# Convolution taps in the outer loop, and two layernorm scalars on ScalarE

### Which function is being tuned?

```python
x = x + 0.5 * ffn(layernorm(x))          # ffn: x @ (W + lora).T + b
x = x + attn(layernorm(x))
x = x + 0.5 * ffn(layernorm(x))

def _layernorm(x, axis=-1, eps=1e-5):
    m = jnp.mean(x, axis=axis, keepdims=True)
    v = jnp.var(x, axis=axis, keepdims=True)
    return (x - m) / jnp.sqrt(v + eps)

def _short_conv(u, w):                   # K = 4 taps along time
    Tn, Kn = (u.shape[1], w.shape[1])
    up = jnp.pad(u, ((0, 0), (Kn - 1, 0), (0, 0)))
    return sum((w[:, j] * up[:, j:j + Tn, :] for j in range(Kn)))

# attn: H, HKV, D = 16, 4, 64
q = _short_conv(x @ Wq.T, cwq); k = _short_conv(x @ Wk.T, cwk); v = _short_conv(x @ Wv.T, cwv)
q = _l2norm(q); k = _l2norm(k)           # t * rsqrt(sum(t * t) + 1e-12)
# gated delta rule over time with gates beta, gk; then RMS norm, gate silu(x @ Wgate.T), Wproj
```

### Which lines change?

The two scalar multiplications of the layernorm, the mean and the negated mean square, go from DVE to ACT, as a copy with a scale read from two new columns of `cpool`. In the convolution, the tap index j becomes the outer loop: all 14 blocks get tap 0, then all get tap 1, and so on. The operations, their operands and their number stay as they were.

```diff
-    cp = np.zeros((128, 8), np.float32)
+    cp = np.zeros((128, 12), np.float32)
...
+    cp[:, 8] = 1.0 / 1024; cp[:, 9] = -1.0 / 1024
...
-            S.op("dve", lambda v: v.tensor_scalar_mul(
-                out=stats[:, 2:3], in0=stats[:, 0:1], scalar1=1.0 / 1024),
-                reads=(buf("st0"),), writes=(buf("st2"),), label=f"ln_mean_{tag}")
-            S.op("dve", lambda v: v.tensor_scalar_mul(
-                out=stats[:, 3:4], in0=stats[:, 1:2], scalar1=-1.0 / 1024),
-                reads=(buf("st1"),), writes=(buf("st3"),), label=f"ln_msq_{tag}")
+            S.op("act", lambda a: a.activation(
+                out=stats[:, 2:3], in_=stats[:, 0:1], func=Act.Copy, scale=cpool[:, 8:9]),
+                reads=(buf("st0"), buf("cpool")), writes=(buf("st2"),), label=f"ln_mean_{tag}")
+            S.op("act", lambda a: a.activation(
+                out=stats[:, 3:4], in_=stats[:, 1:2], func=Act.Copy, scale=cpool[:, 9:10]),
+                reads=(buf("st1"), buf("cpool")), writes=(buf("st3"),), label=f"ln_msq_{tag}")
...
-            for name, raw_sb, raw_b, fm_sb, fm_b, _, _, nmb, _, cwo in PROJ:
-                for mb in range(nmb):
-                    S.op("dve", lambda v, raw_sb=raw_sb, fm_sb=fm_sb, mb=mb, cwo=cwo: v.tensor_scalar_mul(
...
-                    for j in range(1, 4):
-                        S.op("dve", lambda v, raw_sb=raw_sb, fm_sb=fm_sb, mb=mb, j=j, cwo=cwo: v.scalar_tensor_tensor(
...
+            for j in range(4):
+                for name, raw_sb, raw_b, fm_sb, fm_b, _, _, nmb, _, cwo in PROJ:
+                    for mb in range(nmb):
+                        if j == 0:
+                            S.op("dve", lambda v, raw_sb=raw_sb, fm_sb=fm_sb, mb=mb, cwo=cwo: v.tensor_scalar_mul(
...
+                        else:
+                            S.op("dve", lambda v, raw_sb=raw_sb, fm_sb=fm_sb, mb=mb, j=j, cwo=cwo: v.scalar_tensor_tensor(
...
```

More of the change, by code:

```diff
@@ L271, in build_program @@
                  ("trsel", [96, 32]), ("idenF4", [4, 4]),
-                 ("cpool", [128, 8])]:
+                 ("cpool", [128, 12])]:
         din(n, s)
@@ L322, in build_program @@
         selkd = sb("selkd_s", [128, 16], BF16)
-        cpool = sb("cpool_s", [128, 8], F32)
+        cpool = sb("cpool_s", [128, 12], F32)
         fones = sb("fones_s", [128, 128], F32)
@@ new lines, in build_program @@
+            for j in range(4):
[3 more added lines that the diff above has]
+                            S.op("dve", lambda v, raw_sb=raw_sb, fm_sb=fm_sb, mb=mb, cwo=cwo: v.tensor_scalar_mul(
+                                out=fm_sb[:, mb * SEG:(mb + 1) * SEG],
+                                in0=raw_sb[:, mb * PAD: mb * PAD + SEG],
+                                scalar1=cw[:, cwo + mb * 4: cwo + mb * 4 + 1]),
+                                reads=(buf(raw_b), buf("cw")), writes=(buf(fm_b),),
+                                label=f"conv_{name}_{seg}_{mb}_0")
+                        else:
+                            S.op("dve", lambda v, raw_sb=raw_sb, fm_sb=fm_sb, mb=mb, j=j, cwo=cwo: v.scalar_tensor_tensor(
+                                out=fm_sb[:, mb * SEG:(mb + 1) * SEG],
+                                in0=raw_sb[:, mb * PAD + j: mb * PAD + j + SEG],
+                                scalar=cw[:, cwo + mb * 4 + j: cwo + mb * 4 + j + 1],
+                                in1=fm_sb[:, mb * SEG:(mb + 1) * SEG],
+                                op0=Alu.mult, op1=Alu.add),
+                                reads=(buf(raw_b), buf("cw"), buf(fm_b)), writes=(buf(fm_b),),
+                                label=f"conv_{name}_{seg}_{mb}_{j}")
```

### What does the profiler show before the change?

The page is one execution under the profiler, slowest core; times in us unless marked ns, Lnnn a source line. Parts: engine busy times, 40 slices in busy tenths (PEclk is TensorE's granted clock), DMA queues, the critical chain, the costliest instruction groups (busy, mean ns, idle before and its releaser), DMA issues.

```text
span 10487.9 us, 83267 instructions; the slowest of 8 cores (10475.7 to 10487.9 us)
## 1 busy us (share of the span) xinstructions
PE 4444.1 (42%) x21684; PEld 1887.1 (18%) x21684; DVE 3409.8 (33%) x7918; ACT 2802.8 (27%) x7170; POOL 18.9 (0%) x29
## 2 busy tenths in 40 slices
PE   2444444444434444344443444444444444444444
PEld 0111211112111121111211111121111211112111
DVE  2333333332233322333233333323323333332332
ACT  0322223222232222223222232222222223222232
POOL 0000000000000000000000000000000000000000
PEclk8656565565655656556565565656656566565655
DMA  3000000000000000000000000000000000000000
GB/s 74 1 1 16 1 16 1 0 16 1 16 0 17 0 1 16 1 16 0 1 16 1 16 0 1 16 1 16 1 1 16 1 16 1 1 16 1 8 1 9
DMA packets 28771, 87.47 MB, mean 8 GB/s; under 512 B 5354, under 2 KB 7659, under 8 KB 28318
## 3 DMA queue, kind: packets, MB, share of 16 engines
q0 software_dynamic: 14016, 39.65, 1.2%
q1 hardware_dynamic: 14302, 42.49, 1.2%
HBM read 54.67 MB, written 33.55 MB: 8 GB/s over the span
## 4 chain that ended last, share of the span: by engine, by line
PE 37%; DVE 26%; ACT 18%; issue 13%; DVEq 3%; ACTq 2%; DMA 1%; POOL 0%; SPq 0%; POOLq 0%
PE psA L634 5%; PE psF L565 4%; PE psF L847 4%; PE psH L544 3%; DVE ogbuf L834 3%; DVE qfm L701 3%; PE psG L565 3%; DVE obuf L1156 2%; PE psB L1046 2%; ACT hf L550 2%; DVE stats L510 2%; ACT Mpow L981 2%; DVEq L133 2%; PE psC L1010 2%; DVE psB L1052 2%
## 5 line engine op out<-in xcount | busy, mean ns | idle before, releaser
L544 PE MATMUL psH<-iden,hseg 128*128 128x128 bf16 x1536 | 224.6, 301 | 1326.8 <-DVE hseg L534 1075.7
L1052 DVE SCALAR_TENSOR_TENSOR psB<-psB,colpk,maskA_s 128x512 f32<-128x512 f32 x256 | 194.3, 759 | 1668.4 <-PE psB L1046 1668.4
L565 PE MATMUL psF<-wfT,hf 128*128 128x512 bf16 x1024 | 449.0, 618 | 113.6 <-ACT hf L550 113.6
L505 ACT ACTIVATE sqbuf<-xseg 128x1024 bf16<-128x1024 f32 x192 | 202.2, 1053 | 1083.5 <-DVE xseg L576 845.0
L1156 DVE SCALAR_TENSOR_TENSOR obuf<-ointer,colpk,psE 128x64 f32<-128x64 f32 x1024 | 287.1, 280 | 596.3 <-ACT ointer L1150 520.4
L847 PE MATMUL psF<-wpT_s,hf 128*128 128x512 bf16 x1024 | 413.3, 576 | 117.5 <-DVE xseg L853 60.6
L550 ACT ACTIVATE hf<-psH 128x512 bf16<-128x512 f32 x384 | 229.3, 597 | 803.2 <-PE psH L544 803.2
L544 PEld LDWEIGHTS psH<-iden,hseg 128*128 128x128 bf16 x1536 | 133.4, 127 | 1429.2 <-issue 1429.2
L576 DVE TENSOR_TENSOR xseg<-xseg,psF 128x512 f32<-128x512 f32 x128 | 88.0, 687 | 915.2 <-PE psF L571 900.1
L981 ACT ACTIVATE Mpow<-psC 128x256 bf16<-128x256 f32 x640 | 244.3, 382 | 501.8 <-PE psG L970 233.4
L1058 ACT ACTIVATE decb<-psB 128x512 bf16<-128x512 f32 x256 | 152.9, 597 | 694.7 <-DVE psB L1052 694.7
(11 more groups left out here) (212 smaller groups left out, 9561.8 us busy)
## 6 DMA issues: line engine op xcount, KB each, us to landing
xseg<-x SPq DMA_DIRECT2D x16, 2048.0 KB
out<-xseg POOLq DMA_DIRECT2D x16, 2048.0 KB, 7.8
xseg<-ffn_WT SPq DMA_DIRECT2D x8, 512.0 KB
xseg<-wpT SPq DMA_DIRECT2D x8, 512.0 KB
wqT_s<-wqT POOLq DMA_DIRECT2D x1, 2048.0 KB, 17.2
wgT_s<-wgT POOLq DMA_DIRECT2D x1, 2048.0 KB, 15.8
wkT_s<-wkT POOLq DMA_DIRECT2D x1, 1024.0 KB, 9.7
wvT_s<-wvT POOLq DMA_DIRECT2D x1, 512.0 KB, 5.6
```

Of the source, the lines that this page charges most:

```text
L544: S.op("pe", lambda t_, cb=cb, b=b: t_.matmul(out=psH[:, b * 128:(b + 1) * 128], lhsT=src_sb[:, cb * 128:(cb + 1) * 128], rhs=iden[:, :], ...
L565: S.op("pe", lambda t_, cb=cb, nh=nh, pp=pp: t_.matmul(out=pp[:, 0:512], lhsT=hf[:, cb * 128:(cb + 1) * 128], rhs=wfT[:, cb * 1024 + nh * ...
L1052: S.op("dve", lambda v: v.scalar_tensor_tensor(out=psB[:, 0:512], in0=psB[:, 0:512], scalar=colpk[:, 28 + hk:29 + hk], in1=maskA[:, :], op ...
```

### How long did it take before?

| | before |
|---|---|
| time, median of 3 | 10500.23 us (10489.64 to 10520.59) |
| profiled execution, its own time | 10489.49 us |
| span of the profiled core | 10487.9 us, 83267 instructions |
| mean granted TensorE clock, die 0 and die 1 | 0.597 and 0.598 of full speed |
| PE busy | 4444.1 us (42%) |
| DVE busy | 3409.8 us (33%), 7918 instructions |
| ACT busy | 2802.8 us (27%), 7170 instructions |
| chain that ended last | PE 37%; DVE 26%; ACT 18%; issue 13% |

### What was expected?

The prediction took a chain of waits across DVE, ACT and PE, set by the end of q, as the bound. Some 180 us for the convolution and about 15 for the layernorm, on 10500, gave 10695 us, between 10655 and 10740.

### What happened to the run time?

New time over old: 1.0204, so slower.

| | before | after |
|---|---|---|
| time, median | 10495.5 us (8 runs, 10486.6 to 10520.6) | 10713.5 us (8 runs, 10704.3 to 10738.1) |
| ratio | | 1.0204, 95% interval 1.0192 to 1.0217 |
| span, mean of the eight cores | 10483.0 us | 10691.8 us |

The account below looks back on a forecast made before the run.

Parts of the forecast that it names:

- the convolution's term: In the convolution, q ends after 34.9 us instead of 23.7: 11.2 us later in each of 16 segments, some 180 us.
- The layernorm's term: In the layernorm, the mean is free; the mean square's trip to ACT costs 0 to 0.1 us more, 192 times, about 15 us.

### Why was the prediction right?

The prediction said 10695 us, between 10655 and 10740; the kernel took 10713.5.

**Main cause.** The kernel lost its time because the squares of q on ACT, from which a chain over PE and ACT leads to the next DVE operation, wait for the last write to q. With the tap loop outermost this write comes after 50 instead of 32 DVE operations. The convolution stage grew from 399.5 to 580.0 us in 16 segments, 180.5 us, in the changed kernel and with the taps changed alone; the time rose by 218 us (ratio 1.0204, 1.0192 to 1.0217) and by 191 us. With the taps in rounds, but q still finished first, the time was that of before (ratio 0.9999). With the taps as before, but k and v convolved ahead of q, it rose by 299 us (ratio 1.0285).

**The chain, and what counts in it.** The prediction said that the end of q counts, not the end of all 56 operations. This held: the convolution's DVE operations add up to 583.8 us before and 582.9 after (means of eight cores), and the stretch from the first square to the DVE operation at the chain's end kept its length (347.9 and 348.7 us in all) and only moved. It said too that the work of ACT behind the squares of q would hide none of the delay, since k is ready before they are through. This held as well: in the segment shown k was complete at 1682.8 us, and the last q square began at 1690.2.

**The size of the convolution's term.** It said 11.2 us a segment, 180 us, from 0.44 us for a first tap, 0.84 us for a further one, and 0.17 us saved at each of nine switches of tile without a drain. Measured were 11.3 us and 180.5 us. The switches are where they were expected: in the changed kernel a q round began at 1650.07 us, 0.09 us before the v operations ahead of it had ended (1649.36 + 0.80 = 1650.16).

The Trainium skill, in VectorE: DVE Perf Modes, section Rules for kernel authors, says of chained DVE operations that the drain happens regardless. It means the emptying of the pipeline behind every operation, not the drain instruction that this kernel's scheduler puts between dependent operations. The same page's section The DRAIN you can't avoid adds that a next operation that is not held starts earlier. With that the trace agrees: without a drain instruction the next operation started 0.08 us before the end of the last, with one 0.09 us after it.

**The layernorm's term.** The prediction had the mean free and the mean square 0 to 0.1 us dearer, about 15 us in all. The mechanism was right and the size a little low: the small ACT operation took 0.30 us, where the prediction had 0.2 to 0.29 (no row gives the 0.2), and the step from the second reduction to the next DVE operation 0.50 us instead of 0.38, which is 22 us in 192 layernorms. The mean did cost nothing on DVE, which stood idle for 126.9 us ahead of the second reduction in the changed kernel and for 135.9 before. Changed alone, the layernorm cost 15 us (ratio 1.0015, 1.0006 to 1.0023). That this is the 15 forecast is in part luck: it is what was left of 22 us after gains and losses elsewhere that nobody had forecast, 10.2 us more in the chunks and 13.1 less at the projections.

**The term that was missing.** The prediction had 195 us in all, the kernel lost 218. It had no term for TensorE's clock. The traces show the granted clock move between its two levels, 1.2 and 2.4 GHz, at other places than before. The means of eight cores, with the granted clock at the starts of these matmuls as a share of full speed (the last three columns have only the taps changed, only the layernorm, and only the order of q, k and v):

| matmuls | before | after | taps only | layernorm only | order k, v, q |
|---|---|---|---|---|---|
| output projection, ns and clock | 567, 0.617 | 591, 0.570 | 576, 0.598 | 576, 0.599 | 581, 0.589 |
| q projection, ns and clock | 430, 0.896 | 410, 0.933 | 428, 0.899 | 406, 0.940 | 429, 0.895 |

The output projection's 1024 matmuls thus cost 24 us more in the changed kernel, most of the 25.8 us by which the chunk stage grew, and the q projection's 20 us less, which covers what the 64 layernorms ahead of them cost. Over the eight cores of each of the six kernels the length of the chunk stage follows the time of these 1024 matmuls, 0.96 us for each us (correlation 0.98), so what these matmuls gain in time, the stage gains. The output projection is slower in all four kernels that changed the times ahead of it, and the q projection clearly faster only in the two with the layernorm change. No run held the clock fixed, so why it moves at these places stays open. Of the 218 us some 10 are in neither: the slowest core was 14.5 us above the mean of the eight after and 4.9 before. So the convolution's term was right by its cause, and the total came within the range also because the clock's loss in one stage and its gain in another partly offset each other. Whether the costs of the two changes simply add up is open too: 191 and 15 make 206 us against 218, within the intervals.

### What carries over to other kernels?

When loops are interchanged on an engine whose sum of work stays, ask which output the next engine waits for first, and count the operations ahead of its last write. If a whole tile is one dependence, finishing many blocks together means that the first consumer starts at the end; interchange inside the group that one consumer needs, not across groups. A scalar that moves to another engine cost nothing where it ran beside the operation that sets the next step; behind that operation it paid two hand-overs, 0.09 and 0.10 us here.

### What did the runs show of the hardware?

- The granted clock at the 1024 matmuls of the output projection went from 0.617 to 0.570 of full speed and their mean from 567 to 591 ns, though nothing in their own stage was changed apart from when it starts. The four changes elsewhere that moved its start made this stage 9 to 26 us longer.
- A drain instruction between DVE operations of 0.35 or 0.75 us costs 0.17 us: in the changed kernel's convolution the median gap with it is 0.09 us (704 pairs of operations), and without it the next starts 0.08 us before the end of the last (176 pairs). It costs this also between operations on different blocks, which need nothing of each other.
- The copy of one element per partition on ACT, with its scale read from a tile, took 0.30 us; the multiplication on DVE that it replaced took 0.14 to 0.15.
